# Tensor passes of a four-layer graph network: the loads of the turned one-hots go one group ahead of the loads of the hidden activations in SyncE's order

## The chip, the cores and the metric

The kernel runs on one core of a Trainium2 chip. The metric is the device time of one execution in microseconds (us), taken as the median of the runs. Five engines work side by side and meet only through semaphores: TensorE (PE, with its weight loads as PEld), VectorE (DVE), ScalarE (ACT), GpSimd (POOL) and SyncE (SP), whose queue here does nothing but wait and issue DMAs. SyncE takes its instructions strictly in the order in which they are written, so a wait holds back every DMA behind it.

## The reference

Four graph layers in a row on 3125 nodes and 100000 edges, each with a residual and a layer norm. The change lies in the third, whose edge weights come from a small network on the edge's attributes:

```python
h = relu(edge_attr @ w1 + b1)            # 48 -> 48, for fc0 and for fc1
w = h @ w2 + b2                          # 48 -> 320 numbers of its own for each edge
# first convolution ("ten1" in the kernel)
x = node_attr[dst]
msg_s = einsum('ei,eij->ej', x, wa) / 4
msg_v = einsum('ei,eij,ec->ejc', x, wb, sh1) / 4
out = segment_mean(concat(msg_s, msg_v), src)   # then batch norm: s0, v0
# second convolution ("ten2" in the kernel)
path_a = einsum('ei,eij->ej', s0[dst], wa)
path_b = einsum('eic,ec,eij->ej', v0[dst], sh1, wb) / sqrt(3)
node1 = segment_mean((path_a + path_b) / sqrt(20), src)
```

## The kernel before, in words

The edges are sorted once on the chip into tiles of 128 edges, 8 tiles (G) to a group, and there are SGROUPS = 118 groups. (SSTEPS = 59; a loop step handles two groups, s = 0 and s = 1, which use the two halves of every double buffer.) Seven passes run over all 118 groups: gcn1, gcn2, rel1, rel2, ten1, ten2, edge. In a pass each group is first *gathered* (the node values are brought to the edges by a matmul with a one-hot matrix, "turned" so that nodes lie across the partitions) and later *scattered* back to nodes by a matmul with another one-hot.

The preparation has written two things to the chip's memory that the tensor passes ten1 and ten2 read back group by group on SyncE's queue:

- the **turned one-hots** of the destination nodes, 256 KB a group, into `turned[:, s]` (line 456). This load waits on `found`, that is until the gather of the group two before has read the same half of the buffer;
- the **output of the edge network's first layer**, two DMAs of 96 KB a group, into `hidden[:, s]` (line 450). It waits on `weights_ready`, until the weight matmuls of the group two before have read that half.

Below, T(m) is the load of the turned one-hots of group m and H(m) that of its hidden activations. SyncE's order before the change is H(m), T(m), H(m+1), T(m+1) and so on (lines 443 to 456).

TensorE's order in both tensor passes is written out by hand (lines 1010 to 1018), and for a group m it is:

```python
weights(m, half 0)   # W0(m), line 990: the 320 edge weights, tiles 0 to 3, waits for H(m)
gather(m + 1)        # G(m+1), line 948: waits for T(m+1); 24 matmuls in ten1, 48 in ten2
weights(m, half 1)   # W1(m): tiles 4 to 7
scatter(m - 2)       # S(m-2), line 964 in ten1 and 969 in ten2
```

Each half of the weights goes through four banks of PSUM in two steps, u; a step waits on `weights_taken` until VectorE has multiplied what was in those banks. VectorE's order (`tensor_step`) for group m, written from the pick on, is: pick(m+1) from the gather's output (line 1493; in ten2 also 1499); multiply of W1(m), two instructions (1521); add up the picked values (1507; in ten2 also 1509); first half of the sum over group m (1533, in ten1 also 1535); multiply of W0(m+1), two instructions (1521); second half of the sum over m (1533, 1535); in ten1 the vector part of the message (1541), in ten2 the mask for the next pick (1488). GpSimd halves every product between VectorE's multiply and its sum (line 531) and splits messages in three bf16 pieces (536, 541); ScalarE makes the scatter's one-hots (614, 617) and its share of the pieces (689, 693).

Of the kernel before, what the change touches and what calls it, by code (L numbers as in the profile page):

```python
# [9 lines left out]
EP = 128  # L10
HI = NODES // P
G = 8
# [8 lines left out]
SSTEPS = SGROUPS // 2  # L21
# [7 lines left out]
D48 = 48  # L29
ND8 = 8  # L30
# [9 lines left out]
HALF = EP // 2  # L40
# [6 lines left out]
NM = 8  # L47
# [16 lines left out]
def gnn_kernel(nc, x, src, dst, cells, etype, eweight, w1t, b1, w2t, b2, relw1, relb1, relw2, relb2,  # L64
# [5 lines left out]
    with ctx:  # L70
        def sb(name, shape, dt=f32):
            return ctx.enter_context(nc.sbuf_tensor(name, shape, dt))

        def sem(name):
            return ctx.enter_context(nc.semaphore(name))

        def dram(name, shape, dt=f32):
            return nc.dram_tensor(name, shape, dt, kind="Internal").ap()

        sorted_cells = dram("sorted_cells", (EP * ST + SPARE, CELL))  # L80
        by_tile = sorted_cells[0:EP * ST, :].rearrange("(p t) c -> p t c", t=ST)
        lo_rows = dram("lo_rows", (2, ST * EP), bf16)
        turned_of = [dram(f"turned_{n}", (EP, ST * EP), bf16) for n in ("src", "dst")]
        hidden_of = dram("hidden_all", (2 * D48, ST * EP))
# [14 lines left out]
        turned = sb("turned", [EP, 2, G * EP], bf16)  # L99
        lo_wide = sb("lo_wide", [EP, 2, G * EP], bf16)  # L100
        hidden = sb("hidden", [EP, 2, G * EP])
# [8 lines left out]
        ring_ea9 = sb("ring_ea9", [EP, 2, G, ND8 + 1])  # L110
# [147 lines left out]
        loads_begun = sem("loads_begun")  # L258
# [42 lines left out]
        earlier = {name: SGROUPS * turn for name, turn in turn_of.items()}  # L301
# [6 lines left out]
        def wide_group(n):  # L308
            return bass.ds(n * (G * EP), G * EP)

        def group_of(n):
            return bass.ds(n * G, G)
# [4 lines left out]
        def _(sp):  # L317
# [77 lines left out]
            i = SSTEPS - 2  # L395
# [12 lines left out]
            q = sems["gcn1"]  # L408
# [27 lines left out]
            for name in PASSES[1:]:  # L436
                q = sems[name]
                of = turned_of[1 if name in ("ten1", "ten2") else 0]
                if name in ("rel1", "ten1"):
                    sp.sem_inc(q.found, 2)  # L440
                if name == "ten1":
                    sp.sem_inc(q.weights_ready, 8)
                with sp.Fori(0, SSTEPS) as i:
                    for s in range(2):
                        if name in ("ten1", "ten2"):
                            n = 0 if name == "ten1" else 1
                            sp.wait_ge(q.weights_ready, 4 * earlier[name] + 8 * i + 4 * s + 4)
                            sp.sem_inc(loads_begun, 1)
                            for v in range(2):
                                sp.dma_start(  # L450
                                    hidden[HALF * v:HALF * v + D48, s, 0:G // 2 * EP].rearrange("p (u e) -> p u e", e=EP),
                                    hidden_of[n * D48:(n + 1) * D48, wide_group(2 * i + s)].rearrange(
                                        "p (u v e) -> p u v e", v=2, e=EP)[:, :, v, :]).then_inc(q.hidden_in[s], 16)
                        sp.wait_ge(q.found, earlier[name] + 2 * i + s + 1)
                        sp.sem_inc(loads_begun, 1)
                        sp.dma_start(turned[:, s, :], of[:, wide_group(2 * i + s)]).then_inc(q.turned_in[s], 16)
                        if name == "edge":
                            sp.wait_ge(q.found_taken, earlier[name] + 2 * i + s + 1)
                            sp.sem_inc(loads_begun, 1)
                            sp.dma_start(ring_ea9[:, s, :, 1:ND8 + 1],  # L460
                                         by_tile[:, group_of(2 * i + s), NM:NM + ND8]).then_inc(q.ea_in[s], 16)
                sp.wait_ge(q.found, earlier[name] + SGROUPS + 2)
            sp.wait_ge(out_ready, 1)
            sp.dma_start(out, xs[:, :, :]).then_inc(out_stored, 16)
# [277 lines left out]
        def _(pe):  # L742
# [12 lines left out]
            def source_values(i, s):  # L755
                _, values = nc.values_load_multi_w_load_instructions(
                    windows[0:1, 0, group_of(2 * i + s)], engines=[mybir.EngineType.PE], min_val=0, max_val=HI - 1,
                    skip_runtime_bounds_check_because="the window numbers are made on the chip and clamped there")
                return values

            def run_value(i, s):
                _, values = nc.values_load_multi_w_load_instructions(
                    windows[0:1, 1, bass.ds((2 * i + s) * G, 1)], engines=[mybir.EngineType.PE], min_val=0,
                    max_val=WIN - 1,
                    skip_runtime_bounds_check_because="the window numbers are made on the chip and clamped there")
                return values[0]
# [989 lines left out]
```

## Time and profile before

| | us |
|---|---|
| median of three runs | 7825.45 |
| lowest and highest of them | 7820.18, 7832.01 |
| the profiled execution | 7824.25 |
| span of its profile | 7822.4 |
| PE busy, whole span | 5480.3 |
| DVE busy, whole span | 5130.1 |
| first to last group of ten1 (from the second gather to the last) | 1045.35 |
| first to last group of ten2 (likewise) | 1187.25 |

The profile covers one execution. Its own time lies 1.85 us above its span. A row names the line of the kernel, the engine, the operation and the buffers; "<-" behind the idle time names what the engine had been waiting for when it went on. "PEclk" is the clock that TensorE was granted as a share of 2.4 GHz: 0.50 is 1.2 GHz throughout, 1.00 is 2.4 GHz. PE's busy time grows and shrinks with it. A windows row gives the stretch, its length, the busy time of each engine with the count of instructions, PEclk, DMA's share and GB/s; the two windows of ten1 and ten2 run from the start of group 1's gather to that of group 117's. The kernel's time is that of a chain through all passes one after the other, so what a group of ten1 or ten2 takes less or more, counts 118 times in each of the two.

### The profile page before, as it was taken

What the parts mean: (1) busy time and instruction counts of PE and PEld (TensorE: products, weight loads), DVE (VectorE), ACT (ScalarE), POOL (GpSimd) and SP (SyncE); (2) the same over time, 40 slices, a digit from 0 to 9 for tenths busy, and PEclk for the clock granted to TensorE, in tenths of its full rate; (3) what the DMA queues carried; (4) which work ended last, traced back from release to release, by engine and by line L of the source; (5) the groups of instructions that cost most, each with busy time, mean ns of one, the idle gap of its engine ahead of it and who ended that gap; (6) DMA issues with size and microseconds to landing.
All of it is one profiled execution on the core that took longest, in us unless ns stands there. A gap on an engine that the chain in (4) does not pass through costs nothing. (4 is left out here: it accounts for less than half of the span.)

```text
span 7822.4 us, 160548 instructions
## 1 busy us (share of the span) xinstructions
PE 5480.3 (70%) x42188; PEld 3545.8 (45%) x42189; DVE 5130.1 (66%) x8797; ACT 3328.8 (43%) x8343; POOL 2598.3 (33%) x3632
## 2 busy tenths in 40 slices
PE   4444447999666666777677777777767777757776
PEld 1222223444344444555455544544445555545555
DVE  8666664333787676555555557777777778765555
ACT  0333333333111112666566654444434444436665
POOL 1777773000233332111111114444433333321111
PEclk9767666665555555555555556566667777766666
DMA  4111114655443221111111111111111111112221
GB/s 177 48 48 48 48 48 127 192 186 183 128 123 112 60 63 43 42 41 40 32 42 41 41 39 52 50 51 52 52 40 45 45 45 45 45 33 44 44 44 39
DMA packets 482696, 522.81 MB, mean 67 GB/s; under 512 B 173225, under 2 KB 264487, under 8 KB 482664
## 3 DMA queue, kind: packets, MB, share of 16 engines
q1 hardware_dynamic: 425448, 418.83, 19.0%
q10 hardware_dynamic: 32128, 77.83, 2.8%
q0 software_dynamic: 25088, 25.74, 1.0%
q8 instruction: 18, 0.29, 0.0%
q14 instruction: 14, 0.11, 0.0%
HBM read 356.63 MB, written 165.58 MB: 67 GB/s over the span
## 5 line engine op out<-in xcount | busy, mean ns | idle before, releaser
L948 PE MATMUL ps<-parts,turned 128*128 x16992 | 1730.8, 265 | 917.9 <-DMA turned<-turned_dst 536.5
L948 PEld LDWEIGHTS ps<-parts,turned 128*128 128x128 bf16 x16992 | 1398.6, 116 | 1418.9 <-issue 1190.8
L614 ACT ACTIVATE od<-iota,lo_ring 128x128 bf16<-128x128 f32 x4720 | 1443.2, 388 | 1387.3 <-PE ps L969 483.7
L536 POOL TENSOR_TENSOR rest<-message,pieces 128x128 f32<-128x128 f32 (+1 forms) x826 | 517.3, 626 | 2593.2 <-ACT pieces L689 2593.2
L531 POOL TENSOR_TENSOR prod<-prod 128x640 f32<-128x640 f32 x472 | 689.9, 1462 | 1285.4 <-DVE prod L1521 1285.4
L979 PE MATMUL ps<-spr,od 128*128 128x240 bf16 x3776 | 820.4, 397 | 247.9 <-issue 194.0
L990 PE MATMUL ps<-wfc,hidden 49*128 49x320 f32 x3776 | 949.2, 640 | 38.4 <-DVE prod L1521 36.1
L499 POOL DMA_INDIRECT sorted_cells<-cell,row_at x784 | 824.1, 1051 | 398.4 <-issue 247.0
L1521 DVE TENSOR_TENSOR prod<-ps,chosen 128x640 f32<-128x640 f32 x944 | 750.8, 822 | 125.0 <-PE ps L990 74.6
L1464 DVE TENSOR_TENSOR prod<-ps,region 128x1024 f32<-128x1024 f32 x236 | 289.1, 1225 | 662.8 <-PE ps L948 662.8
L1474 DVE TENSOR_TENSOR spr<-pieces,region 128x1920 bf16<-128x1920 bf16 x590 | 680.0, 1153 | 13.3 <-POOL pieces L541 11.9
L979 PEld LDWEIGHTS ps<-spr,od 128*128 128x128 bf16 x3776 | 480.3, 138 | 453.4 <-issue 320.2
L617 ACT ACTIVATE od<-od,ones 128x1024 bf16<-128x1024 bf16 x590 | 677.1, 1148 | 19.1
L689 ACT CAST pieces<-message 128x128 bf16<-128x128 f32 (+1 forms) x826 | 249.7, 302 | 1009.4 <-DVE message L1447 608.5
L831 PE MATMUL ps<-spr,turned 128*128 128x512 bf16 x588 | 288.1, 628 | 542.5 <-DVE od L1165 542.5
L990 PEld LDWEIGHTS ps<-wfc,hidden 49*128 49x128 f32 x3776 | 478.4, 273 | 222.3 <-issue 123.5
L693 ACT CAST pieces<-rest 128x128 bf16<-128x128 f32 (+1 forms) x826 | 255.4, 309 | 643.9 <-POOL rest L536 643.9
L614 ACT ACTIVATE meta<-iota,cell 128x128 bf16<-128x128 f32 x784 | 239.6, 388 | 653.6 <-DVE cell L1333 653.6
L541 POOL TENSOR_TENSOR pieces<-rest,pieces 128x128 bf16<-128x128 f32 (+1 forms) x826 | 428.0, 518 | 241.5 <-ACT pieces L693 241.5
L1468 DVE TENSOR_REDUCE message<-prod 128x128 f32<-128x1024 f32 (+1 forms) x354 | 447.6, 1264 | 12.2
L1493 DVE TENSOR_TENSOR spr<-ps,region 128x320 f32<-128x320 f32 x472 | 209.8, 486 | 320.6 <-PE ps L948 320.4
L942 PE MATMUL ps<-parts,turned 128*128 x1888 | 261.5, 219 | 204.5 <-issue 202.4
(241 smaller groups left out, 6731.8 us busy)
## 6 DMA issues: line engine op xcount, KB each, us to landing
turned<-turned_src SPq DMA_DIRECT2D x472, 256.0 KB, 2.7
lo_wide<-lo_rows SPq DMA_DIRECT2D x236, 256.0 KB, 3.9
turned<-turned_dst SPq DMA_DIRECT2D x236, 256.0 KB, 2.8
hidden_all<-prod ACTq DMA_DIRECT2D x118, 384.0 KB, 4.1
hidden<-hidden_all SPq DMA_DIRECT2D x472, 96.0 KB, 2.3
sorted_cells<-blank ACTq DMA_DIRECT2D x2, 15104.0 KB, 72.9
cell<-sorted_cells SPq DMA_DIRECT2D x118, 256.0 KB, 4.1
turned_dst<-turned SPq DMA_DIRECT2D x118, 256.0 KB, 4.1
```

The source lines that it names most:

```text
L499: pool.indirect_dma_start(sorted_cells, bass.IndirectOffsetOnAxis(ap=row_at[:, s, j:j + 1], axis=0), cell[:, s, j, :], None).then_inc(move ...
L531: T.tensor_tensor(of[:, :, :, 0:ni // 2], of[:, :, :, 0:ni // 2], of[:, :, :, ni // 2:ni], ALU.add).then_inc(q.halved, 1)
L536: T.tensor_tensor(rest[:, s, :, 0:width], message[:, s, :, 0:width], pieces[:, s, :, 0:width], ALU.subtract).then_inc(q.rest_ready, 1)
L541: T.tensor_tensor(pieces[:, s, :, 2 * width:3 * width], rest[:, s, :, 0:width], pieces[:, s, :, width:2 * width], ALU.subtract).then_inc(q ...
L614: last = A.activation(to[:, j, :], iota[:, 0:EP], ACT.Abs, bias=lo(j), scale=-1.0)
L617: return A.activation(to, to, ACT.Relu, bias=ones[:, 0:1], scale=-1.0).then_inc(done, 1)
L948: last = M.matmul(o, lhs, view[:, part, bass.ds(of[j] * width, width)], start=part == 0, stop=part == PARTS - 1)
L979: last = M.matmul(banks(4, 7)[:, bass.ds(of[j] * WSTRIDE, WIN * WIDE)], lhs, spr[:, s, j, :], start=False, stop=False, skip_group_check=True)
L990: last = M.matmul(bank(2 + 2 * (u % 2) + v)[:, 0:W2], hidden[rows, s, u * EP:(u + 1) * EP], wfc2[n][rows, :], start=True, stop=True)
L1468: V.tensor_reduce(to, wide, X, ALU.add).then_inc(q.message_ready, 1)
L1474: V.tensor_tensor(spr[:, s, :, :].rearrange("p g (h n two) -> p g h n two", h=WIN, two=2), bc(pieces[:, s, :, 0:WIDE].rearrange("p g (n tw ...
L1521: V.tensor_tensor(prod[:, 2 * u:2 * u + 2, :].rearrange("p g (j i) -> p g j i", i=ni), ps[:, b:b + 2, 0:W2].rearrange("p g (j i) -> p g j ...
```

## The change

In ten1 and ten2 the two loads are issued in another order: T(m+1) now stands ahead of H(m). T(0) is issued ahead of the loop, which runs one step less and holds T(i,1), H(i,0), T(i+1,0), H(i,1); what is left of the loads stands behind it. The waits of each load and the loads themselves are the same, and in the other passes the order is as before.

```diff
-                with sp.Fori(0, SSTEPS) as i:
-                    for s in range(2):
-                        if name in ("ten1", "ten2"):
-                            n = 0 if name == "ten1" else 1
-                            sp.wait_ge(q.weights_ready, 4 * earlier[name] + 8 * i + 4 * s + 4)
-                            sp.sem_inc(loads_begun, 1)
-                            for v in range(2):
-                                sp.dma_start(
-                                    hidden[HALF * v:HALF * v + D48, s, 0:G // 2 * EP].rearrange("p (u e) -> p u e", e=EP),
-                                    hidden_of[n * D48:(n + 1) * D48, wide_group(2 * i + s)].rearrange(
-                                        "p (u v e) -> p u v e", v=2, e=EP)[:, :, v, :]).then_inc(q.hidden_in[s], 16)
-                        sp.wait_ge(q.found, earlier[name] + 2 * i + s + 1)
-                        sp.sem_inc(loads_begun, 1)
-                        sp.dma_start(turned[:, s, :], of[:, wide_group(2 * i + s)]).then_inc(q.turned_in[s], 16)
...
+                def turned_load(i, s):
+                    sp.wait_ge(q.found, earlier[name] + 2 * i + s + 1)
+                    sp.sem_inc(loads_begun, 1)
+                    sp.dma_start(turned[:, s, :], of[:, wide_group(2 * i + s)]).then_inc(q.turned_in[s], 16)
+
+                def hidden_load(i, s):
+                    n = 0 if name == "ten1" else 1
+                    sp.wait_ge(q.weights_ready, 4 * earlier[name] + 8 * i + 4 * s + 4)
+                    sp.sem_inc(loads_begun, 1)
+                    for v in range(2):
+                        sp.dma_start(
+                            hidden[HALF * v:HALF * v + D48, s, 0:G // 2 * EP].rearrange("p (u e) -> p u e", e=EP),
+                            hidden_of[n * D48:(n + 1) * D48, wide_group(2 * i + s)].rearrange(
+                                "p (u v e) -> p u v e", v=2, e=EP)[:, :, v, :]).then_inc(q.hidden_in[s], 16)
+
+                if name in ("ten1", "ten2"):
+                    turned_load(0, 0)
+                    with sp.Fori(0, SSTEPS - 1) as i:
+                        turned_load(i, 1)
+                        hidden_load(i, 0)
+                        turned_load(i + 1, 0)
+                        hidden_load(i, 1)
+                    turned_load(SSTEPS - 1, 1)
+                    hidden_load(SSTEPS - 1, 0)
+                    hidden_load(SSTEPS - 1, 1)
```

The first place is the body of ten1's loop on SyncE (SP). `turned<-turned_dst` is T, the two rows of `hidden<-hidden_all` are one H; `tensor_found` is the semaphore that T waits on, `tensor_weights_ready` that of H. Before:

```order
L450 ISA [waits tensor_weights_ready]
L450 DMA hidden<-hidden_all 48x4x128
L450 ISA
L450 DMA hidden<-hidden_all 48x4x128
L454 REGISTER_ALU
L456 REGISTER_ALU [waits tensor_found]
L456 DMA turned<-turned_dst 128x1024
L447 REGISTER_ALU
L450 ISA [waits tensor_weights_ready]
L450 DMA hidden<-hidden_all 48x4x128
L450 ISA
L450 DMA hidden<-hidden_all 48x4x128
```

These are H(m), T(m) and H(m+1). The same place in the changed kernel:

```order
L446 ISA [waits tensor_found]
L446 DMA turned<-turned_dst 128x1024
L450 ISA
L453 ISA [waits tensor_weights_ready]
L453 DMA hidden<-hidden_all 48x4x128
L453 ISA
L453 DMA hidden<-hidden_all 48x4x128
L444 ISA
L446 ISA [waits tensor_found]
L446 DMA turned<-turned_dst 128x1024
L450 REGISTER_ALU
L453 REGISTER_ALU [waits tensor_weights_ready]
```

These are T(m+1), H(m), T(m+2) and the wait of H(m+1): each T has moved past one H with its wait, and no wait was added.

The second place is where ten1's loop on SyncE ends and what stands behind it, in the changed kernel:

```order
L453 DMA hidden<-hidden_all 48x4x128
L460 REGISTER_ALU
L460 COMPARE_AND_BRANCH
L446 DMA turned<-turned_dst 128x1024 [waits tensor_found]
L453 DMA hidden<-hidden_all 48x4x128 [waits tensor_weights_ready]
L453 DMA hidden<-hidden_all 48x4x128
L453 DMA hidden<-hidden_all 48x4x128 [waits tensor_weights_ready]
L453 DMA hidden<-hidden_all 48x4x128
L446 DMA turned<-turned_dst 128x1024 [waits tensor_found]
```

Behind the loop stand T(117), H(116) and H(117) of ten1, and then T(0) of ten2, which waits until ten1's last gather is done.

## Rows read from the trace of the kernel before

**Rows 1.** Costliest groups of the page: count | busy us, mean ns | idle, releasers.

```profile
L948 PE MATMUL ps<-parts,turned 128*128 x16992 | 1730.8, 265 | 917.9 <-DMA turned<-turned_dst 536.5
```

**Rows 2.** Windows, second to last gather: us; busy PE, PEld, DVE, ACT, POOL; PEclk; DMA.

```profile
4661.78:5707.13 1045.35, 804.83 (x7379) 517.43 (x7377) 830.22 (x1392) 500.23 (x1265) 506.82 (x578) 0.60 0.18 51
5753.82:6941.07 1187.25, 854.73 (x10161) 635.31 (x10161) 946.55 (x1396) 481.79 (x1265) 434.42 (x578) 0.72 0.16 45
```

**Rows 3.** Timeline, one group of ten1 (start, duration; SPq is SP's queue; [idle before]).

```profile
5016.75 2.51 PE L990 MATMUL ps<-wfc,hidden 49*128 49x320 f32 x8
...
5019.19 0.82 PE L964 MATMUL ps<-pieces,od 128*128 128x28 bf16 x24
...
5019.31 0.82 DVE L1521 TENSOR_TENSOR prod<-ps,chosen 128x640 f32<-128x640 f32 x1 [0.24 <-PE ps L990]
5019.52 0.82 SPq L450 DMA_DIRECT2D hidden<-hidden_all  x2
...
5020.18 2.50 PE L990 MATMUL ps<-wfc,hidden 49*128 49x320 f32 x8 [0.17 <-DVE prod L1521]
...
5020.65 0.35 SPq L456 DMA_DIRECT2D turned<-turned_dst  x1
...
5024.16 1.90 PE L948 MATMUL ps<-parts,turned 128*128 x24 [1.48 <-DMA turned<-turned_dst]
...
5025.99 2.17 PE L990 MATMUL ps<-wfc,hidden 49*128 49x320 f32 x8
5026.23 0.89 DVE L1493 TENSOR_TENSOR spr<-ps,region 128x320 f32<-128x320 f32 x2 [0.96 <-PE ps L948]
```

**Rows 4.** The DMA queue's own waits, 4680 to 5700 and 5800 to 6930.

```profile
SPq L448 <- PE ps L990: 799.4, 113, 7.6
...
SPq L448 <- PE ps L990: 911.8, 110, 8.9
```

**Rows 5.** DMA issues, whole run: KB each, median us to landing.

```profile
turned<-turned_dst SPq DMA_DIRECT2D x236, 256.0 KB, 2.8
...
hidden<-hidden_all SPq DMA_DIRECT2D x472, 96.0 KB, 2.3
```

**Rows 6.** DVE's waits in ten1, 4680 to 5700: us in total, times, longest.

```profile
DVE spr L1493 <- PE ps L948: 96.5, 112, 1.3
DVE prod L1521 <- PE ps L990: 70.7, 229, 0.5
DVE message L1541 <- DVE tsum L1535: 20.3, 114, 0.2
DVE prod L1521 <- DVE tsum L1535: 19.4, 75, 0.3
```

**Rows 7.** DVE's waits in ten2, 5800 to 6930.

```profile
DVE spr L1493 <- PE ps L948: 203.8, 110, 3.2
DVE prod L1521 <- DVE message L1533: 24.7, 111, 0.2
```

**Rows 8.** Lines 1541 and 1488: duration in ns, least, median and most.

```profile
L1541 DVE TENSOR_TENSOR message<-tsum,meta x118: 257/755/903, 4671.1 to 5721.3; 128x96 f32<-128x96 f32 x118
...
L1488 DVE TENSOR_TENSOR mask<-meta,region x118: 274/973/987, 5748.1 to 6941.4; 128x120 f32 x116, 128x120 f32<-128x120 f32 x2
```

**Rows 9.** POOL's halving of W0's products beside line 1541, from ten1's timeline.

```profile
5014.31 1.52 POOL L531 TENSOR_TENSOR prod<-prod 128x640 f32<-128x640 f32 x1 [1.06 <-DVE prod L1521]
...
5015.19 0.76 DVE L1541 TENSOR_TENSOR message<-tsum,meta 128x96 f32<-128x96 f32 x1 [0.18 <-DVE tsum L1535]
```

**Rows 10.** Timeline of ten2 at the lower clock: gather to the next weights.

```profile
5772.81 3.41 PE L948 MATMUL ps<-parts,turned 128*128 x48 [2.66 <-DMA turned<-turned_dst]
...
5776.15 2.51 PE L990 MATMUL ps<-wfc,hidden 49*128 49x320 f32 x8
...
5778.59 0.81 PE L969 MATMUL ps<-pieces,od 128*128 128x16 bf16 x24
...
5779.33 2.50 PE L990 MATMUL ps<-wfc,hidden 49*128 49x320 f32 x8
```

More of the change, by code:

```diff
@@ L442, in _ @@
                     sp.sem_inc(q.weights_ready, 8)
-                with sp.Fori(0, SSTEPS) as i:
-                    for s in range(2):
-                        if name in ("ten1", "ten2"):
-                            n = 0 if name == "ten1" else 1
-                            sp.wait_ge(q.weights_ready, 4 * earlier[name] + 8 * i + 4 * s + 4)
-                            sp.sem_inc(loads_begun, 1)
-                            for v in range(2):
-                                sp.dma_start(
-                                    hidden[HALF * v:HALF * v + D48, s, 0:G // 2 * EP].rearrange("p (u e) -> p u e", e=EP),
-                                    hidden_of[n * D48:(n + 1) * D48, wide_group(2 * i + s)].rearrange(
-                                        "p (u v e) -> p u v e", v=2, e=EP)[:, :, v, :]).then_inc(q.hidden_in[s], 16)
-                        sp.wait_ge(q.found, earlier[name] + 2 * i + s + 1)
-                        sp.sem_inc(loads_begun, 1)
-                        sp.dma_start(turned[:, s, :], of[:, wide_group(2 * i + s)]).then_inc(q.turned_in[s], 16)
[L457 to L461, printed above, removed]
@@ new lines, in _ @@
+                if name in ("ten1", "ten2"):
[8 more added lines that the diff above has]
+                    hidden_load(SSTEPS - 1, 1)
+                else:
+                    with sp.Fori(0, SSTEPS) as i:
+                        for s in range(2):
+                            turned_load(i, s)
+                            if name == "edge":
+                                sp.wait_ge(q.found_taken, earlier[name] + 2 * i + s + 1)
+                                sp.sem_inc(loads_begun, 1)
+                                sp.dma_start(ring_ea9[:, s, :, 1:ND8 + 1],
+                                             by_tile[:, group_of(2 * i + s), NM:NM + ND8]).then_inc(q.ea_in[s], 16)
```

## The prediction

> **What bounds the kernel now.** I began with the page's costliest groups. The gather's matmuls (line 948) have sat idle for 536.5 us waiting for `turned<-turned_dst` [rows 1]; only ten1 and ten2 load that, so the stall belongs to their 236 groups, some 2.3 us each. The reader should not book it yet: PE idle time is worth something only where PE's lateness sets the end of a group.
>
> Next come windows from the second gather of each pass to its last [rows 2]. They hold 116 periods, so a group takes 1045.35 / 116 = 9.01 us in ten1 and 1187.25 / 116 = 10.23 us in ten2. PE is busy for 6.94 and 7.37 us of them, DVE for 7.16 and 8.16 us. No engine is full: the period is a loop of waits.
>
> The timeline shows the loop [rows 3]. In one group of ten1 PE runs W1 (5016.75), S (5019.19), W0 (5020.18, to 5022.68) and then stands still until G at 5024.16. SP issued T only at 5020.65, right behind the two DMAs of H (5019.52), and H was waiting for the end of W1. So T, whose half of the buffer was free since the gather of two groups before, is issued behind a wait that it doesn't share. The queue's own waits say the same: 799.4 us at H's wait over 113 groups of ten1 and 911.8 us over 110 of ten2, 7.1 and 8.3 us a group [rows 4], all spent with the next T standing behind it. T needs 2.8 us to land [rows 5], and from its issue to G are 3.51 us, of which the rest is semaphore and the gather's own start. G late means the pick late (0.96 us of DVE's wait before 5026.23), and the pick is at the head of everything that DVE does for the group.
>
> What does the stall cost DVE? In ten1 it waits 96.5 us for the gather and 70.7 us for the weights (W1 stands behind G on PE) in 113 groups, 1.48 us each; 39.7 us more are waits for its own writes, which stay [rows 6]. In ten2 it waits 203.8 us for the gather over 110 groups, 1.85 us each [rows 7]. This, and not the 2.3 us of PE, is what can be won.
>
> **The change part by part.** Nothing is added or taken away: the same three DMAs a group with the same waits. Moved: T(m+1) past H(m).
>
> T's issue. T(m+1) now waits only for G(m-1), and stands behind H(m-1), issued one period earlier. G(m-1) ends before W1(m-2) does, whose end frees H(m); so the order of the queue becomes that of the events. T(m+1) is issued at the end of G(m-1) and is needed at G(m+1), two periods less one gather later: at least 2 x 7.5 - 1.9 = 13 us, against 2.8 us of landing [rows 3, 5]. Gain on PE: the whole stall. If T were one full period later than I read it, there would still be some 5 us.
>
> H's issue. H(m+1) now also stands behind T(m+2), which waits for G(m). On PE G(m) comes before W1(m-1), for which H(m+1) waits anyway: no added wait. One issue of T (0.35 us) may lie ahead, before the wait ends. From the end of W1(m-1) to the landing of H(m+1): 0.26 us to the first issue (5019.26 to 5019.52), 0.82 for both issues, 2.3 to land, 3.4 us [rows 3, 5]. It is needed at W0(m+1), one period and an S after W1(m-1) ended, 7.5 + 0.8 = 8.3 us. Slack 4.9 us, so this costs nothing; without that cover H would stall PE at W0.
>
> What is late next. With G free, follow DVE, which has the longest row of work. Its own floor is the busy time plus the waits that it causes itself: in ten1 7.16 + 39.7 / 113 = 7.51 us, in ten2 8.16 + 24.7 / 110 = 8.38 us [rows 2, 6, 7]. Inside this lies a wait disguised as work: line 1541 takes 755 ns in the median and 257 at best, line 1488 973 and 274 [rows 8]. In the timeline 1541 starts at 5015.19 and ends at 5015.95, just after POOL's halving (5014.31 to 5015.83) [rows 9]. This halving starts when DVE has multiplied W0's products, so it moves along with DVE, and I keep the long durations in the floor.
>
> The Trainium skill, SBUF — State Buffer, Who interferes with whom, says that a VectorE instruction with two SBUF inputs and a GpSimd instruction that reads SBUF exclude each other for the whole instruction, and one with a PSUM input doesn't take part. The trace agrees: both lines have two SBUF inputs. By that rule the lock stays; if it fell away in the new arrangement, the floors would be 7.51 - 0.50 = 7.01 and 8.38 - 0.70 = 7.68 us. The rule also answers a worry: GpSimd's line 536 will now run beside the pick, which reads PSUM, and would not stretch it.
>
> PE's floor. At 1.2 GHz one group of ten1 is: W1 to S 2.44, S to W0 0.99, W0 2.50, G to W1 (5024.16 to 5025.99) 1.83, together 7.76 us [rows 3]. For ten2 at that clock: G to W1 3.34, W1 to S 2.44, S to W0 0.74, W0 2.50, together 9.02 us [rows 10]. The granted clock was 0.60 of full speed in ten1 and 0.72 in ten2, and at that mixture PE's busy time is 6.94 and 7.37 us [rows 2], under DVE's floor in both. Whether the stall's removal moves the clock no row shows. I take the mixture of before with a small surcharge, since single groups at the lower clock go over DVE's floor: 7.60 us in ten1 (between 7.51 and 7.76), 8.45 us in ten2 (between 8.38 and 9.02, near the floor, since one group over it is made up by the next at the higher clock).
>
> The other engines: ACT is busy 500.23 / 116 = 4.3 us a group and POOL 4.4 us in ten1, less in ten2 [rows 2], and both follow DVE.
>
> Sum: ten1 116 x (9.01 - 7.60) = 164 us, ten2 116 x (10.23 - 8.45) = 206 us, together 370 us off. The profiled execution took 7824.25 us (span 7822.4, 1.85 around it), 1.2 us below the median of the three runs, so the sum serves for both: 7824 - 370 = 7454, and I say 7455. Pass starts and ends are left as they are: the first groups of a pass find their loads done or nearly so either way. At full gain (both DVE floors) it is 174 + 215 = 389 us, 7435.
>
> **The rivals.**
> *PE becomes the bound.* If PE stays at 1.2 GHz, the periods are 7.76 and 9.02 us: 116 x (1.25 + 1.21) = 285 us off, 7539. For it: ten1 was granted 0.60, near the lower level, though PE was busy for 77% of it. Against it: ten2 had 0.72 with long idle spells, and a PE that never waits has no reason in these rows to be granted less. 0.17.
> *Another wait takes part of the place.* The hand-over from DVE to PE (W0's second step waits until DVE has multiplied W1's last banks), the scatter's pieces from POOL, or H. Half the gain would be left: 7640, the middle of 7570 to 7750. Against it, for ten1: pick 0.89, two multiplies of 0.82 each, the second half of W0 1.25 and G 1.90 make 5.7 us from one pick to the next along that hand-over, of 7.51 [rows 3]; in ten2 G is 3.4 [rows 10] and the pick one instruction longer, which comes nearer to its 8.38. 0.07.
> *Faster than the floor.* The lock on lines 1541 and 1488 loosens because POOL's work shifts: up to 116 x (0.50 + 0.70) = 139 us more than the full gain, 7296; a third of it would give 7390. For it nothing but that POOL is idle half the time. 0.05.
> *The load isn't what G waits for.* If the wait for several semaphores is put down wrongly, and the register load ahead of G sets its start, nothing changes: 7824. Against it: W0 had ended 1.48 us before G, and T's issue and 2.8 us of landing account for all but 0.7 us of the time up to it [rows 3, 5]. 0.03.
> *Slower: H becomes the late load.* H(m+1) now stands behind a 256 KB load in the same queue. It costs from the point where it lands over 4.9 us later than worked out above, and makes the kernel slower only from 4.9 + 1.48 = 6.4 us on in ten1, that is when it needs 8.7 us to land instead of 2.3. At 10 us to land, it would be 1.3 us a group worse than now in ten1 and about as before in ten2: 7824 + 116 x 1.3 = 7975. Against it: even both loads end to end are 2.8 + 2.3 = 5.1 us [rows 5], and DMA's share was 0.18. 0.02.
>
> **How the numbers follow.** My forecast has 0.66. The range of 7420 to 7560 holds nearly all of it (0.63), the PE rival but for its far end (0.16) and a little of the others (0.02), about 0.81. The forecast's own range is 7430 to 7500. Within 0.2% (15.6 us), about what a measurement of this kernel can tell from no change, lies only the fourth rival, 0.03; slower 0.02; faster 0.95.
>
> **What would show it.** Idle time before line 948 put down to `turned<-turned_dst` near nothing. Gathers every 7.6 us in ten1 and 8.45 in ten2; DVE busy about 95% of these windows, and its wait of line 1493 for line 948 under 0.3 us a group. SP waiting for `found` too, with T issued right behind G. Lines 1541 and 1488 still at 0.75 and 0.97 us. PEclk in the two windows tells my forecast from the PE rival: no less than 0.60 and 0.72, or 0.5 with the long periods. A wait of line 990 for `hidden` would be the last rival, periods of 8.3 us or more without either the third step's failure: that DVE is next.

## The result and the profile after

| | before | after |
|---|---|---|
| median, us | 7822.82 (4 runs) | 7404.47 (4 runs) |
| lowest and highest, us | 7811.90, 7832.01 | 7396.17, 7409.46 |
| profiled execution / span, us | 7824.25 / 7822.4 | 7409.46 / 7407.6 |

The change takes 418 us off. The ratio is 0.9465, with a 95% interval of 0.9448 to 0.9481. The forecast was 7455 with a range of 7420 to 7560: the direction and the mechanism came out, but the time lies 16 us below the range. A gain of 370 us had been summed, and even the full gain of 389 us, with both passes at DVE's floor, was exceeded.

The kernel's line numbers behind the change are 15 higher (948 is now 963, 990 is 1005, 1521 is 1536, 1541 is 1556, 1488 is 1503). The row of the costliest groups that answers to [rows 1]:

```profile
L963 PE MATMUL ps<-parts,turned 128*128 x16992 | 1632.9, 259 | 378.9 <-issue 366.3
```

The 536.5 us behind `turned_dst` are gone from it. The same windows as in [rows 2], from the second gather to the last:

```profile
4672.19:5525.32 853.13, 714.17 (x7378) 476.92 (x7376) 797.52 (x1390) 499.14 (x1264) 507.03 (x577) 0.77 0.22 62
5572.15:6525.71 953.56, 819.61 (x10161) 586.25 (x10161) 927.89 (x1393) 480.83 (x1265) 433.76 (x577) 0.82 0.20 56
```

A group of ten1 takes 853.13 / 116 = 7.35 us (9.01 before) and one of ten2 953.56 / 116 = 8.22 us (10.23 before). That is 192 + 234 = 426 us. The span fell by 415; the other 11 us are the stretch ahead of ten1, which in this one execution took 4667.9 us to the first gather against 4657.5. Its code is the same, and over the executions of the experiments below the pick of ten1's group 1 starts anywhere between 4650.5 and 4671.8 us, so they say nothing of the change. TensorE's granted clock rose from 0.60 to 0.77 in ten1 and from 0.72 to 0.82 in ten2. The waits of DVE, in ten1 (4690 to 5500), where [rows 6] stood:

```profile
DVE prod L1536 <- DVE tsum L1550: 26.4, 96, 0.3
DVE message L1556 <- DVE tsum L1550: 19.6, 110, 0.2
DVE prod L1536 <- PE ps L1005: 4.6, 14, 0.3
```

and in ten2 (5590 to 6500), where [rows 7] stood:

```profile
DVE prod L1536 <- DVE message L1548: 20.6, 93, 0.2
DVE prod L1536 <- PE ps L1005: 3.8, 17, 0.2
```

DVE no longer waits for the gather at all, and hardly for the weights. What SP waits for in ten1 (4690 to 5500), where [rows 4] showed only the wait of H:

```profile
SPq L445 <- PE ps L963: 458.8, 110, 6.1
SPq L451 <- PE ps L1005: 140.1, 111, 1.8
```

Line 445 is T's wait, line 451 H's. SP now stands mostly at T's, that is, it follows the gathers. The timeline of a little over one group of ten1 (start, duration), which answers to [rows 3]:

```profile
5002.86 1.64 PE L963 MATMUL ps<-parts,turned 128*128 x24
...
5004.33 1.53 POOL L546 TENSOR_TENSOR prod<-prod 128x640 f32<-128x640 f32 x1 [1.05 <-DVE prod L1536]
5004.43 1.35 PE L1005 MATMUL ps<-wfc,hidden 49*128 49x320 f32 x8
5004.73 0.35 SPq L446 DMA_DIRECT2D turned<-turned_dst  x1
...
5005.22 0.76 DVE L1556 TENSOR_TENSOR message<-tsum,meta 128x96 f32<-128x96 f32 x1 [0.18 <-DVE tsum L1550]
5005.90 0.88 DVE L1508 TENSOR_TENSOR spr<-ps,region 128x320 f32<-128x320 f32 x2
...
5006.02 0.83 SPq L453 DMA_DIRECT2D hidden<-hidden_all  x2
...
5006.70 1.54 DVE L1536 TENSOR_TENSOR prod<-ps,chosen 128x640 f32<-128x640 f32 x2
...
5008.16 0.80 DVE L1522 TENSOR_REDUCE chosen<-spr 128x128 f32<-128x640 f32 x1
...
5008.32 2.50 PE L1005 MATMUL ps<-wfc,hidden 49*128 49x320 f32 x8 [0.37 <-DVE prod L1536]
5008.89 0.67 DVE L1548 TENSOR_REDUCE message<-prod 128x64 f32<-128x512 f32 x1
...
5010.76 1.78 PE L963 MATMUL ps<-parts,turned 128*128 x24
```

The reader should see two things. T (5004.73) is issued right behind a gather (5002.86, to 5004.50), and the gather of 5010.76 starts when W0 is done, with no idle time of its own. And DVE's instructions overlap: the pick starts at 5005.90, while line 1556 by its duration ends at 5005.98; line 1522 lasts 0.80 us, but the next starts 0.73 us after it.

The two durations that held a wait in disguise are as in [rows 8]:

```profile
L1556 DVE TENSOR_TENSOR message<-tsum,meta x118: 258/755/899, 4681.5 to 5539.3; 128x96 f32<-128x96 f32 x118
...
L1503 DVE TENSOR_TENSOR mask<-meta,region x118: 272/971/980, 5566.2 to 6528.3; 128x120 f32 x116, 128x120 f32<-128x120 f32 x2
```

### The profile page after: what moved, and what is told of

It reads as the page before. It is cut to its first block and busy times, and to the rows that moved or that the text cites. A ratio compares the mean times of both kernels' runs of the same rounds, so it can differ in the third digit from the quotient of the medians.

```text
span 7407.6 us, 160512 instructions
## 1 busy us (share of the span) xinstructions
PE 5370.3 (72%) x42188; PEld 3469.2 (47%) x42189; DVE 5081.2 (69%) x8797; ACT 3329.2 (45%) x8343; POOL 2602.6 (35%) x3632
## 5 line engine op out<-in xcount | busy, mean ns | idle before, releaser
L963 PE MATMUL ps<-parts,turned 128*128 x16992 | 1632.9, 259 | 378.9 <-issue 366.3
L963 PEld LDWEIGHTS ps<-parts,turned 128*128 128x128 bf16 x16992 | 1323.6, 112 | 868.5 <-issue 659.3
L1005 PE MATMUL ps<-wfc,hidden 49*128 49x320 f32 x3776 | 842.1, 570 | 77.0 <-DVE prod L1536 67.8
L1536 DVE TENSOR_TENSOR prod<-ps,chosen 128x640 f32<-128x640 f32 x944 | 732.1, 813 | 60.5 <-DVE tsum L1550 27.1
L1005 PEld LDWEIGHTS ps<-wfc,hidden 49*128 49x128 f32 x3776 | 398.1, 233 | 261.5 <-DVE prod L1536 153.6
L957 PE MATMUL ps<-parts,turned 128*128 x1888 | 261.6, 219 | 204.5 <-issue 204.4
L1471 DVE TENSOR_TENSOR prod<-ps,ring_ea 128x432 f32<-128x432 f32 x354 | 175.4, 551 | 327.7 <-PE ps L963 327.7
```

Source lines behind the costliest of these rows:

```text
L963: last = M.matmul(o, lhs, view[:, part, bass.ds(of[j] * width, width)], start=part == 0, stop=part == PARTS - 1)
L1005: last = M.matmul(bank(2 + 2 * (u % 2) + v)[:, 0:W2], hidden[rows, s, u * EP:(u + 1) * EP], wfc2[n][rows, :], start=True, stop=True)
L1536: V.tensor_tensor(prod[:, 2 * u:2 * u + 2, :].rearrange("p g (j i) -> p g j i", i=ni), ps[:, b:b + 2, 0:W2].rearrange("p g (j i) -> p g j ...
```

## The experiments

Every kernel of the experiments was timed beside runs of the kernel before on the same chip; their medians lay between 7816.2 and 7819.2 us. The period of a pass is taken from the pick of its group 1 to that of group 117, 116 periods, by the windows of one profiled execution each. Where the code of a pass was the same, its period varied by up to 0.07 us from one trace to the next. The line numbers shift again by a few with each edit; the buffers in a row tell which instruction is meant.

| kernel | us | ratio, 95% interval | ten1, ten2: us a group | PEclk |
|---|---|---|---|---|
| before | 7822.8 | | 9.01, 10.24 | 0.60, 0.72 |
| after | 7404.5 | 0.9465 (0.9448 to 0.9481) | 7.36, 8.23 | 0.77, 0.81 |
| ten1 only | 7632.9 | 0.9765 (0.9749 to 0.9781) | 7.36, 10.21 | 0.77, 0.72 |
| ten2 only | 7594.1 | 0.9715 (0.9698 to 0.9731) | 8.94, 8.23 | 0.61, 0.81 |
| swap in group | 7401.8 | 0.9469 (0.9453 to 0.9485) | 7.36, 8.23 | 0.78, 0.82 |
| two parts | 7400.9 | 0.9470 (0.9454 to 0.9486) | 7.36, 8.23 | 0.55, 0.71 |
| dup after | 7564.1 | 0.9671 (0.9653 to 0.9689) | 8.01, 8.95 | 0.70, 0.73 |
| dup before | 7827.7 | 1.0012 (1.0002 to 1.0023) | 8.99, 10.23 | 0.61, 0.71 |
| pick first | 7349.1 | 0.9397 (0.9380 to 0.9414) | 6.96, 8.23 | 0.83, 0.82 |
| mask early | 7355.8 | 0.9412 (0.9395 to 0.9429) | 7.36, 7.80 | 0.78, 0.83 |
| both moves | 7296.4 | 0.9335 (0.9314 to 0.9356) | 6.92, 7.82 | 0.83, 0.83 |
| both, two parts | 7318.6 | 0.9360 (0.9342 to 0.9377) | 7.20, 7.68 | 0.55, 0.78 |

**Do the two passes add up?** The new order in one pass, the old one in the other:

```diff
-                if name in ("ten1", "ten2"):
+                if name == "ten1":
                     turned_load(0, 0)
...
+                elif name == "ten2":
+                    with sp.Fori(0, SSTEPS) as i:
+                        for s in range(2):
+                            hidden_load(i, s)
+                            turned_load(i, s)
```

> The new order of loads in ten1 alone, ten2 as before. The trace after the change has ten1's groups at 7.35 us instead of 9.01: 116 x 1.66 = 192 us off, so about 7630. Theory (each pass is a loop of its own, the gains add up): 7630, with ten2's groups still at 10.2 us. Rival (one pass's state carries over into the other, for example TensorE's granted clock): ten2's period in this run differs from 10.23 by over 0.1 us, and the two single gains don't add up to 418 us.

> The new order in ten2 alone. The trace after the change has ten2's groups at 8.22 us instead of 10.23: 116 x 2.01 = 233 us off, so about 7590. Theory: 7590, ten1 still at 9.0 us a group, and this gain and that of ten1 alone make up 418 us. Rival as for ten1 alone.

Against the median of 7819.1 the gains are 186 and 225 us, together 411, where the whole change gave 418; each interval reaches some 13 us to either side, so the two don't differ. The unchanged pass kept its period in the first run (10.21 us) and was 0.07 us shorter in the second (8.94); each changed pass has the period that it has in the full change. The passes are loops of their own, as far as these runs can tell.

**Does it matter how far T runs ahead?** T and H change places inside the group, without the peeled load:

```diff
-                    turned_load(0, 0)
-                    with sp.Fori(0, SSTEPS - 1) as i:
-                        turned_load(i, 1)
-                        hidden_load(i, 0)
-                        turned_load(i + 1, 0)
-                        hidden_load(i, 1)
-                    turned_load(SSTEPS - 1, 1)
-                    hidden_load(SSTEPS - 1, 0)
-                    hidden_load(SSTEPS - 1, 1)
+                    with sp.Fori(0, SSTEPS) as i:
+                        for s in range(2):
+                            turned_load(i, s)
+                            hidden_load(i, s)
```

> T and H change places inside the group: T(m), H(m), T(m+1), H(m+1). Each T then stands behind the H of the group before it instead of behind its own. Theory (what cost the time is only that T stood behind the wait of its own group's H): T(m+1) is issued about 1.4 us after the end of W1(m-2), lands 3.2 us later, and is needed about 10.5 us after that end, so there are 6 us to spare and the time is that of the changed kernel, about 7404. Rival (the depth matters, a load must be free to start as soon as its buffer is): part of the 418 us is lost, 7450 or more, with idle time before the gather put down to the load.

7401.8 us and the same periods: no difference from the full change. SP's waits in ten1 (4690 to 5500) are now at H's wait alone, with the next T standing behind it:

```profile
SPq L451 <- PE ps L1000: 600.5, 111, 7.8
```

So T may stand behind a wait that ends later than its own, here that of the H of the group before. What cost the time was to stand behind the one wait that ended too late for it, and one place in the queue was enough to get past it.

**Was DVE in the old loop, is it in the new one, and what does an instruction cost?** One more sum over the picked values in each group, into a buffer that nobody reads:

```diff
+        spare = sb("spare", [EP, G, F])
...
                     dve.wait_ge(q.found_taken, earlier[name] + n + 2)
+                    V.tensor_reduce(spare[:, :, :], picked_s, X, ALU.add)
                     last = V.tensor_reduce(chosen[:, s, :, 0:F], picked_s, X, ALU.add)
```

> The same extra instruction in the kernel before. Theory (the old period is a loop from the end of W1 over SP's two H issues, T's issue and landing, and G back to W1, in which DVE doesn't take part): DVE waits 0.85 us for the gather in ten1 and 1.85 in ten2, the 0.73 us go into these waits, and the time stays at 7823 to 7840. Rival (DVE is in the loop): 171 us more, 7990.

> The changed kernel with one more instruction for DVE in each of the 236 groups: the sum over the picked values (line 1522) is also written to a spare buffer that nobody reads. It takes 802 ns by its row, but the next instruction in DVE's queue starts 726 ns after it. Theory (DVE's queue sets the period, and what counts is the distance from start to start): ten1's and ten2's periods grow by 0.73 us, 236 x 0.726 = 171 us, about 7575. Rival one (the duration of the row counts, as in the floor of the prediction): 0.80 us, 189 us, about 7593. Rival two (DVE has slack): under 100 us more.

In the kernel before the 236 instructions of 0.80 us cost next to nothing: 0.12%, with an interval from 0.02% to 0.23%. They went into DVE's waits, as the wait for the gather shows in ten1 and in ten2 (4690 to 5690 and 5790 to 6900; 96.5 and 203.8 us in [rows 6, 7]):

```profile
DVE spr L1494 <- PE ps L949: 34.1, 90, 0.6
...
DVE spr L1494 <- PE ps L949: 118.9, 108, 2.4
```

In the changed kernel the same instructions cost 160 us. The windows from pick to pick with the extra instruction:

```profile
4670.39:5599.25 928.86, 773.27 (x7384) 515.31 (x7384) 881.27 (x1508) 500.36 (x1265) 508.33 (x578) 0.70 0.20 58
5647.23:6685.82 1038.59, 884.74 (x10166) 639.10 (x10164) 1012.78 (x1510) 482.19 (x1266) 434.93 (x579) 0.73 0.18 51
```

ten2 grew from 8.23 to 8.95 us a group, by 0.73: the distance from start to start, not the 0.80 of the row. ten1 grew by 0.64; there the wait between line 1550 and the multiply behind it, 0.28 us in the mean, shrank to 0.23 us, and the waits for TensorE all but went. So the new period is DVE's queue, and its instructions count with their distance, about 0.08 us less than they last.

**Does TensorE take part?** The gathers of the tensor passes leave out the third of their three matmuls, that is the lowest bf16 part of the node values, so this kernel computes something less exact:

```diff
+                            used = PARTS - 1 if tensor else PARTS
-                            for part in range(PARTS):
+                            for part in range(used):
                                 last = M.matmul(o, lhs, view[:, part, bass.ds(of[j] * width, width)],
-                                                start=part == 0, stop=part == PARTS - 1)
+                                                start=part == 0, stop=part == used - 1)
```

> The changed kernel, and the gathers of ten1 and ten2 leave out the third of their three matmuls (the lowest bf16 part of the node values). TensorE has a third less to do in line 963. Theory (DVE sets the end of a group): at most DVE's last waits for the weights go, 6.4 us in ten1 and 3.8 us in ten2, so 7404 or up to 15 us less. Rival (TensorE takes part in the period): G is 0.4 to 0.6 us shorter in ten1 and 0.7 to 1.1 us in ten2, and 116 times half of it or more would go, 7300 or less.

7400.9 us and the same periods to one hundredth of a microsecond, although TensorE has a third less to do in the gather. But look at its clock, pick to pick:

```profile
4655.16:5509.46 854.30, 803.90 (x6454) 502.53 (x6456) 799.88 (x1392) 500.32 (x1265) 508.04 (x578) 0.55 0.22 62
5554.92:6509.15 954.23, 820.27 (x8310) 560.98 (x8310) 928.43 (x1393) 482.32 (x1266) 434.93 (x579) 0.71 0.20 56
```

With 924 matmuls fewer in ten1, PE is busy for 804 us instead of 714 (the window of the full change above), because its granted clock fell from 0.77 to 0.55. The period did not follow: 90 us more of TensorE's time in ten1 were covered by DVE's queue. So what was tested is not less TensorE time but more of it, and DVE still sets the period.

This run does not test the rival *PE becomes the bound*, though. That rival had PE at 1.2 GHz with all of the gather, 7.76 us a group in ten1. With two parts, a stretch of this trace at the lower clock (granted 0.50) has its gathers at 5006.83 and 5013.82, 6.99 us apart, below DVE's 7.36. The full gathers were never run at such a clock. What speaks against the rival is the trace of the changed kernel: the clock rose to 0.77 and 0.82, and DVE hardly waits for TensorE.

**How much of lines 1556 and 1503 is a wait?** In ten1 the pick goes ahead of the vector part of the message; in ten2 the mask is made half a period earlier and one group ahead, where GpSimd is idle (it leaves `pick`; the first two masks stand ahead of the loop):

```diff
                     if before:
-                        finish(*before)
+                        add_half(*before, 1)
                     if nxt:
                         pick(*nxt)
+                    if before and name == "ten1":
+                        turn_vectors(*before)
```

```diff
...
                     add_half(i, s, 0)
+                    if after:
+                        make_mask(*after)
...
```

> The changed kernel; in ten1 DVE picks from the gather first and does the vector part of the message (line 1556) behind it. Theory (most of the 755 ns of line 1556 is a wait for GpSimd's halving, and the own-write wait of 0.18 us ahead of it goes too): the pick fills that time, ten1's period falls by 0.5 to 0.65 us, 58 to 75 us, about 7340, and line 1556's median falls to 300 to 400 ns. Rival one (755 ns is what the instruction costs): nothing or 0.18 us a group, 7384 to 7404. Rival two (TensorE becomes the bound at once): the period stays over 7.1 us with waits for lines 963 and 1005.

> The changed kernel; in ten2 the mask for the pick is made half a period earlier, behind the first half of the sum, where GpSimd is idle for nearly 2 us and DVE waits 0.23 us for its own write. Theory (the 971 ns of the mask are a wait for GpSimd's halving): the mask falls to about 0.28 us and hides in the own-write wait, ten2's period falls from 8.22 by 0.8 us to about 7.4, 93 us, about 7310. Rival one (the instruction costs 971 ns anywhere): 0 to 0.2 us a group, 7380 to 7404. Rival two (TensorE, busy for 7.07 us of a group in ten2, takes over): the period stays at 7.6 us or more, with waits of DVE for line 963; 7330 or more.

Line 1556 fell to a mean of 248 ns in ten1 (4680 to 5470) and line 1503 to 272 in ten2 (5570 to 6450):

```profile
L1556 DVE TENSOR_TENSOR message<-tsum,meta 128x96 f32<-128x96 f32 x113 | 28.0, 248 | 0.0
```

```profile
L1503 DVE TENSOR_TENSOR mask<-meta,region 128x120 f32 x113 | 30.8, 272 | 0.0
```

So some two thirds of both durations were a wait, and the trace of the changed kernel says for what. In the middle of each pass, over 112 groups, every execution of line 1556 ended 0.113 to 0.120 us after the end of GpSimd's halving beside it (5005.98 against 5005.86 in the timeline above), and every one of line 1503 0.138 to 0.144 us after. At the end of ten1 (5539.32) and the start of ten2 (5574.53) they stand in their old place with no halving beside them, and last 0.258 and 0.272 us. The Trainium skill, SBUF — State Buffer, Who interferes with whom, says that a VectorE instruction with two SBUF inputs contends with a GpSimd instruction that reads SBUF, and that the port they share is locked exclusively; these rows agree. The gain, though, was 0.40 us a group in ten1 and 0.43 in ten2, under what I had expected for both, 0.5 to 0.65 and 0.8. The next wait took the rest, in ten1 and in ten2 respectively:

```profile
DVE prod L1536 <- PE ps L1005: 43.7, 114, 0.9
```

```profile
DVE spr L1511 <- PE ps L963: 45.1, 55, 1.4
```

These are 0.38 us a group in ten1, and 0.40 in ten2 where half of the groups wait up to 1.4 us. TensorE now takes part in the period.

**Both together, and less work for TensorE.**

> The changed kernel with both moves on DVE: the pick ahead of the vector part of the message in ten1, the mask made early in ten2. Alone they gave 7349 and 7356, that is 55 and 49 us off the changed kernel's 7404. Theory (the two passes are loops of their own): the gains add up, 7404 - 104 = 7300, with ten1's groups at 6.96 us and ten2's at 7.80. Rival: the passes influence each other and it stays over 7320.

> As both moves, and the gathers of ten1 and ten2 leave out the third of their three matmuls (the lowest bf16 part of the node values). In the changed kernel that brought nothing. With both moves DVE waits for TensorE again, 0.39 us a group in ten1 (line 1005) and 0.40 in ten2 (line 963). Theory (TensorE now takes part in the period in ten2 through the gather): ten2's period falls from 7.80 to about 7.45, some 40 us, and ten1's by 0 to 0.2 us; 7235 to 7265. Rival (DVE alone sets the period here too): as both moves, 7300.

Both moves gave 7296.4 us, what their gains add up to, and the fastest version here: 6.65% under the kernel before and 108 us under the change. The second kernel has TensorE do a third less in the gathers of this one, and it brought nothing: 7318.6, where 7235 to 7265 was expected. That it is slower can't be told from the whole time, since the two intervals overlap; the passes tell more. Its windows, below those of both moves:

```profile
4660.70:5463.76 803.06, 671.09 (x7378) 452.18 (x7378) 739.98 (x1393) 500.63 (x1265) 507.94 (x578) 0.83 0.23 66
5510.67:6418.08 907.41, 773.98 (x10162) 562.24 (x10160) 854.97 (x1393) 482.48 (x1266) 430.55 (x578) 0.83 0.21 58
```

```profile
4656.46:5491.70 835.24, 787.86 (x6450) 489.89 (x6448) 754.03 (x1392) 500.53 (x1265) 507.25 (x578) 0.55 0.22 63
5537.60:6428.02 890.42, 721.10 (x8306) 489.86 (x8306) 860.39 (x1394) 482.44 (x1266) 430.33 (x578) 0.78 0.21 60
```

In ten2 the period fell as expected in direction, from 7.82 to 7.68 us. In ten1 it rose from 6.92 to 7.20: the clock fell from 0.83 to 0.55, and the weight matmuls, which nobody had touched, show what that is (both moves 4690 to 5440, then with two parts 4690 to 5460):

```profile
L1005 PE MATMUL ps<-wfc,hidden 49*128 49x320 f32 x1732 | 365.8, 543 | 31.6 <-issue 16.8 <-DVE prod L1539 14.8
```

```profile
L1006 PE MATMUL ps<-wfc,hidden 49*128 49x320 f32 x1708 | 509.0, 742 | 22.3 <-issue 18.8 <-DVE prod L1540 3.5
```

DVE's waits for them grew (both moves, then with two parts, each 4690 to 5460):

```profile
DVE prod L1539 <- PE ps L1005: 38.3, 111, 0.8
```

```profile
DVE prod L1540 <- PE ps L1006: 63.6, 206, 0.9
```

A group's wait for them went from 0.34 to 0.59 us, where its period grew by 0.28. My expectation held TensorE's clock fixed while it took TensorE's work away, and in ten1 it failed by its sign.

## Why the prediction was right in its mechanism and wrong in its size

**T's issue, the stall on PE.** Right. T follows the gathers, the stall is gone, and the swap inside the group shows that the place behind its own group's H was its only cause.

**H's issue costs nothing.** Right: no row of line 1005 waits for `hidden`, in the full change or with H moved less.

**The old period was a loop of waits.** Right, and DVE's work was not part of it: 171 us more of it cost 0.12% there.

**DVE is next.** Right: the same instruction costs its full distance in ten2, and TensorE's time in ten1 could grow by 90 us without changing the period.

**"Its own floor is the busy time plus the waits that it causes itself."** This is the step that failed. It gave 7.51 and 8.38 us; measured are 7.35 and 8.22, 0.16 us less in both, 37 us over the 232 periods. The busy time was read from a loop that stalled. Ahead of a stall an instruction's whole duration counts as busy; if the next one is queued already, the last 0.08 us of it are covered. Before, DVE stood still for TensorE three times a group in ten1 and once in ten2 (341 and 110 times over 113 and 110 groups [rows 6, 7]); now nearly never. DVE's busy time per group fell with them, from 7.16 to 6.88 us in ten1 and from 8.16 to 8.00 in ten2, though it does the same work. Three stalls of 0.08 us make 0.24 of the 0.28 us in ten1 and one makes 0.08 of the 0.16 in ten2. Another 0.04 or so in each is in the distances themselves: from the start of a group's first multiply to that of its second they fell from a median of 0.742 to 0.731 us in ten2. Why they did is not shown. The waits went a little the other way: in ten1 those for DVE's own writes rose from 0.35 to 0.42 us a group and 0.04 are left for TensorE, in ten2 0.19 and 0.03, so 6.88 + 0.42 + 0.04 = 7.34 and 8.00 + 0.19 + 0.03 = 8.22.

The sum of the distances from start to start would have given it, out of the trace of before. An estimate from that trace: the medians of the twelve distances of a group, or the duration less 0.08 us where a stall for TensorE follows (the wait ahead of W0's multiply in ten1 counted as one for DVE's own write), add up to 7.37 us in ten1 and 8.26 in ten2. That makes 116 x (9.01 - 7.37) + 116 x (10.23 - 8.26) = 419 us, or 7405.

**The surcharge for TensorE at the lower clock,** 0.09 and 0.07 us a group, 19 us. It wasn't there: DVE's waits for TensorE are 4.6 and 3.8 us in all. I took the clock's mixture of before, and it rose. What ten1's period would be at 0.55 with the full gathers, no run shows.

These two, 37 + 19 = 56 us, are the whole difference between the 370 us of the sum and the 426 us of the two windows. Without the surcharge alone the sum would have been 7435, inside the range. The range's lower end lay only 15 us under this full gain by the same floor, so it had no room for an error of 37 us in the floor itself.

**The rival below the floor** (a loosened lock) was not what happened: both lines last as long as before. But the lock was real, and breaking it by order gave 108 us more. The other rivals did not come about either: no wait took the stall's place, G did wait for the load, and H stayed early.

## What to carry to other kernels

In an in-order DMA queue, ask of each load whether a wait ahead of it ends too late for the moment at which the load is needed; one place was worth 5.3% here, and a later wait with time to spare cost nothing. The floor of an engine that is to become the bound is the sum of the distances from start to start where it runs without a stall, not its busy time in a trace in which it stalls; a duplicated instruction measures one such distance. An instruction that lasts three times its least duration in nearly every row may be a wait, and if its end follows another engine's end by the same amount each time, as here, it is a place for a reorder. Less work for an engine that isn't the bound need not mean less time of it.

## What the runs showed of the hardware

Taking work from TensorE lowered its granted clock, and in ten1 the rest of its work slowed by more than had been saved. With a third of the gather's matmuls gone, ten1's clock fell from 0.77 to 0.55 under DVE's period of 7.36 us. In the faster version it fell from 0.83 to 0.55, with the untouched weight matmuls going from a mean of 543 to 742 ns and the period from 6.92 to 7.20 us. The clock over the whole execution fell in all four runs of either kernel, from at least 0.643 to at most 0.606 and from at least 0.650 to at most 0.613. In ten2 it fell as well, from 0.81 to 0.71 and from 0.83 to 0.78, and there the faster version's period still came down, from 7.82 to 7.68 us. The opposite way, the change itself took away idle time and the clock rose from 0.60 to 0.77 in ten1 and from 0.72 to 0.82 in ten2. The Trainium skill, TensorE: Matmul & The Clock Gate, Part 1, says that the throttled clock is the default and activity releases it; the direction of these comparisons agrees.

A DVE instruction covers some 0.08 us of the one ahead of it when it is queued in time: 0.80 us of duration, 0.73 us of cost. A DVE instruction with two inputs in SBUF that lasts 0.25 to 0.27 us by itself lasted 0.76 to 0.97 us beside GpSimd's halving.
